# Loads issued in order of need at the start of a fused attention kernel, and a product on zeros in TensorE's first wait

## The diff under test

SyncE now waits for the q part of w0 before it issues the v part and then w1; it waits for w1 before w2. From pair 3 on, each pair's weights are waited for and a set of constants follows behind them: wo0 and the masks behind pair 3, the rows behind 4, a1 behind 5, a2 and the turned ctx behind 6, a3 behind 7. ScalarE rounds w2 after q of pair 1 was copied instead of ahead of the first exponentials, and GpSimd takes w2's remainder behind the normalization of unit 0. TensorE runs one fp32 product on zeros, 256 columns, ahead of its wait for ctx's remainder.

```diff
             sp.dma_start(col[:], cols).then_inc(col_loaded, 16)
+            sp.wait_ge(w_first_loaded[0], 16)
+            load_first(2)
             load_w(1)
-            load_first(2)
             sp.dma_start(ident[:], ident_in).then_inc(ident_loaded, 16)
+            sp.wait_ge(w_loaded[1], 16)
             load_w(2)
-            sp.dma_start(mask_in1.rearrange("p b t -> p (b t)"),
-                         mask1.broadcast_to([P, B * TOK])).then_inc(mask1_loaded, 16)
-            sp.dma_start(mask_in2[:].rearrange("p b t -> p (b t)"),
-                         mask2.broadcast_to([P, B * TOK])).then_inc(mask2_loaded, 16)
-            sp.dma_start(row[:], rows.broadcast_to([P, N_ROWS])).then_inc(row_loaded, 16)
-            sp.dma_start(wo0[:], wo0_t).then_inc(wo0_loaded, 16)
-            for b in range(B):
-                sp.dma_start(h_t[:, b, :, 0:TOK], ctx_t[b].rearrange("c f t -> f c t")).then_inc(ctx_loaded, 16)
-            later = [(a1_w, wa1, wa1_loaded), (a2_w, wa2, wa2_loaded), (a3_w, wa3, wa3_loaded)]
+            later = {3: [(wo0, wo0_t, wo0_loaded)], 4: [(row, rows.broadcast_to([P, N_ROWS]), row_loaded)],
+                     5: [(a1_w, wa1, wa1_loaded)], 6: [(a2_w, wa2, wa2_loaded)], 7: [(a3_w, wa3, wa3_loaded)]}
             for m in range(RAW, PAIRS):
                 bank, before = USES[f"v0_{m - RAW}_{B - 1}"]
                 sp.wait_ge(w_ready[bank], before + 1)
                 load_w(m)
-                if later and m % 2 == 1:
-                    dst, src, loaded = later.pop(0)
+                sp.wait_ge(w_loaded[m % RAW], 16 * (m // RAW + (m % RAW > 0)))
+                for dst, src, loaded in later[m]:
                     sp.dma_start(dst[:], src).then_inc(loaded, 16)
-            for dst, src, loaded in later:
-                sp.dma_start(dst[:], src).then_inc(loaded, 16)
+                if m == RAW:
+                    ...
+                if m == PAIRS - 2:
+                    ...
@@ tensor
+            def stay_awake(columns):
+                pe.matmul(ps_s[:, 0, 0, 0:columns], zeros[:, 0:P], zeros[:, 0:columns], start=True, stop=True)
@@ piece0
                         if m == 0 and t % 3 == 0:
+                            if s == 1 and c == 0 and what == "q":
+                                stay_awake(LEN)
                             pe.wait_ge(z_split, s + 1)
@@ scalar
             round_w(1)
-            round_w(2)
             exps0(0)
             copy_q0(1)
+            round_w(2)
             copy_k0(1)
@@ gpsimd
             split_w(1)
-            split_w(2)
             normalize(0)
             for n in range(TAIL + 2):
+                if n == 0:
+                    split_w(2)
                 normalize(n + 1)
```

More of the change, by code:

```diff
@@ L365, in _ @@
                 load_w(m)
-                if later and m % 2 == 1:
-                    dst, src, loaded = later.pop(0)
+                sp.wait_ge(w_loaded[m % RAW], 16 * (m // RAW + (m % RAW > 0)))
+                for dst, src, loaded in later[m]:
                     sp.dma_start(dst[:], src).then_inc(loaded, 16)
-            for dst, src, loaded in later:
-                sp.dma_start(dst[:], src).then_inc(loaded, 16)
+                if m == RAW:
+                    sp.dma_start(mask_in1.rearrange("p b t -> p (b t)"),
+                                 mask1.broadcast_to([P, B * TOK])).then_inc(mask1_loaded, 16)
+                    sp.dma_start(mask_in2[:].rearrange("p b t -> p (b t)"),
+                                 mask2.broadcast_to([P, B * TOK])).then_inc(mask2_loaded, 16)
+                if m == PAIRS - 2:
+                    for b in range(B):
+                        sp.dma_start(h_t[:, b, :, 0:TOK], ctx_t[b].rearrange("c f t -> f c t")).then_inc(ctx_loaded, 16)
             sp.dma_start(amask[:], mask3.rearrange("b l s -> l b s")).then_inc(amask_loaded, 16)
@@ L506, in _ @@
             for _ in range(3):
-                pe.matmul(ps_s[:, 0, 0, :], zeros[:, 0:P], zeros, start=True, stop=True)
+                stay_awake(B * LEN)
             piece0("q", 0)
```

## The program it belongs to

```python
# x, ctx: (16, 128, 256); 16 heads of 64; columns 0:128 use weight set 0, 128:256 set 1
for i in range(2):
    h = einsum('od,bdl->bol', Wqkv[i], x[:, :, s:e])
    h = h + einsum('od,bdl->bol', Winj[i], ctx[:, :, s:e])
q, k, v = split(concatenate(chunks, 2), 3, axis=1)
prob = softmax(einsum('bndi,bndj->bnij', q + r_w_bias, k) * 0.125)
x = layernorm(Wo @ einsum('bnij,bndj->bndi', prob, v) + bo + x)
# then: cross attention with a key mask + MLP; cross attention + MLP; grouped-query attention
```

## Baseline

| what | value |
|---|---|
| time, median of 3 runs | 255.65 us (255.53 to 256.04) |
| profiled execution | 256.72 us, span 254.9 us on its slowest core |
| spans of the 8 cores | 252.5 to 254.9 us, granted clock 0.972 to 0.989 |
| PE busy | 232.1 us, 91% of the span |
| DVE / ACT / POOL busy | 63% / 58% / 33% |
| share of the chain that ended last | PE 75%, DVE 15%, ACT 4%, DMA 3% |
| issues on SyncE | x 0.73, w0 part q 1.22, ctx 1.72, w0 part k 2.19, columns 2.70, w1 3.17, w0 part v 3.64, w2 6.07 us |
| a pair's weights (768 KB), issue to landing | 3.7 / 7.1 / 9.8 us (min / median / max of all weight loads); 6.6 us the median of the seven whole pairs |
| DMA share in 9 to 12 us | 1.01 |

### Profiler output for the unedited kernel

The page is one execution under the profiler, slowest core; times in us unless marked ns, Lnnn a source line. Parts: engine busy times, 40 slices in busy tenths (PEclk is TensorE's granted clock), DMA queues, the critical chain, the costliest instruction groups (busy, mean ns, idle before and its releaser), DMA issues.

```text
span 254.9 us, 5358 instructions; the slowest of 8 cores (252.5 to 254.9 us)
## 1 busy us (share of the span) xinstructions
PE 232.1 (91%) x2122; PEld 188.8 (74%) x2122; DVE 160.2 (63%) x308; ACT 148.4 (58%) x412; POOL 84.2 (33%) x76
## 2 busy tenths in 40 slices
PE   7599999999999999899999999999989999787661
PEld 2498888878888788797878788787749788655550
DVE  2238566455666453357998961837793449999943
ACT  3248476576766645326755686036659159989910
POOL 6044274744637414420300228676020301000101
PEclk9679999999999999999999999999999999999995
DMA  5999519406200000000993000000000000000000
GB/s 129 286 360 324 156 17 254 129 16 171 90 0 3 0 4 0 3 0 0 269 278 118 1 3 3 0 0 3 0 1 3 0 3 0 4 0 3 0 23 21
DMA packets 4696, 17.02 MB, mean 67 GB/s; under 512 B 704, under 2 KB 2496, under 8 KB 4032
## 3 DMA queue, kind: packets, MB, share of 16 engines
q1 hardware_dynamic: 4672, 16.68, 22.0%
HBM read 16.42 MB, written 0.26 MB: 65 GB/s over the span
## 4 chain that ended last, share of the span: by engine, by line
PE 75%; DVE 15%; ACT 4%; DMA 3%; issue 2%; SPq 0%; POOLq 0%; ACTq 0%; POOL 0%; DVEq 0%
PE ps_w L416 11%; PE ps_t L477 6%; PE ps_w L428 6%; PE ps_s L607 6%; PE ps_s L445 6%; PE ps_t L467 6%; PE ps_t L568 4%; DVE probs L1083 4%; PE ps_w L660 4%; DVE negmax L1091 3%; PE ps_w L669 3%; PE ps_s L622 3%; PE ps_s L669 3%; DMA z_raw<-ctx_dram 3%; PE ps_w L499 3%; DVE sums_inv L1098 2%
## 5 line engine op out<-in xcount | busy, mean ns | idle before, releaser
L1535 ACT ACTIVATE probs<-probs,negmax 128x128 f32<-128x128 f32 (+1 forms) x128 | 44.0, 418 | 15.4 <-DVE negmax L1091 15.1
L1702 POOL TENSOR_TENSOR probs<-probs,rsum 128x1024 f32<-128x1024 f32 (+1 forms) x16 | 29.4, 1840 | 40.2 <-DVE rsum L954 39.5
L1484 ACT ACTIVATE probs<-ps_s,negmax 128x256 f32<-128x256 f32 x64 | 29.6, 480 | 2.1 <-DVE negmax L959 1.8
L1542 ACT COPY pt<-ps_t 128x512 f32<-128x512 f32 x40 | 21.6, 582 | 13.9 <-PE ps_t L568 13.6
L1098 DVE RECIPROCAL sums_inv<-ps_s 64x128 f32<-64x128 f32 (+1 forms) x20 | 19.1, 956 | 15.3 <-PE ps_s L624 7.5
L1091 DVE TENSOR_REDUCE negmax<-probs 128x4 f32<-128x512 f32 (+1 forms) x40 | 26.6, 673 | 0.6
L416 PE MATMUL ps_w<-z_hi,w_hi 128*128 128x256 f32 x64 | 20.6, 322 | 3.4 <-DVE z_lo L980 3.0
L568 PE MATMUL ps_t<-ident,probs 128*128 128x128 f32 x160 | 21.9, 277 | 0.6 <-ACT probs L1535 0.6
L568 PEld LDWEIGHTS ps_t<-ident,probs 128*128 128x128 f32 x160 | 17.9, 141 | 4.8 <-issue 2.4
L1083 DVE SCALAR_TENSOR_TENSOR probs<-ps_s,mask_t 128x512 f32<-128x512 f32 x24 | 16.4, 683 | 6.6 <-PE ps_s L700 3.8
L1692 POOL TENSOR_TENSOR w_lo<-w_raw,w_hi 128x1024 fp32r<-128x1024 f32 x7 | 16.6, 2371 | 11.5 <-ACT w_hi L1463 11.5
(11 more groups left out here) (165 smaller groups left out, 531.6 us busy)
## 6 DMA issues: line engine op xcount, KB each, us to landing
w_raw<-w_dram SPq DMA_DIRECT2D x7, 768.0 KB, 6.6
m_w<-wm_dram SPq DMA_DIRECT2D x2, 2048.0 KB, 13.6
a_w<-wa_dram SPq DMA_DIRECT2D x2, 1024.0 KB, 10.6
row<-rows_dram SPq DMA_DIRECT2D x1, 1376.0 KB, 12.6
w_raw<-w_dram SPq DMA_DIRECT2D x3, 256.0 KB, 7.7
a_w<-wa_dram SPq DMA_DIRECT2D x1, 704.0 KB, 8.5
wo<-wo_t_dram SPq DMA_DIRECT2D x1, 512.0 KB, 13.0
z_raw<-x_dram SPq DMA_DIRECT2D x1, 256.0 KB, 2.8
```

The costliest lines, as they stand in the source:

```text
L1484: ins = nc.scalar.activation(probs[:, slot, j * LEN:(j + 1) * LEN], ps_s[:, n % 2, h, it * LEN:(it + 1) * LEN], ACT.Exp, bias=negmax[:, sl ...
L1535: ins = nc.scalar.activation(part, part, ACT.Exp, bias=negmax[:, n % 4, j:j + 1], scale=1.0)
L1702: nc.gpsimd.tensor_tensor(pv, pv, rsum[:, n % 4, first:4].unsqueeze(2).broadcast_to(list(pv.shape)), ALU.mult).then_inc(probs_ready, 1)
```

## Forecast, written ahead of the run

The prediction took ctx's load to bound the start, with TensorE gapless from 23 us to layer 0's end. Terms 1.8 + 2.4 - 0.3 gave about 3.9 us saved, so 251.7 us, range 249.9 to 253.8.

## On the chip

The edit saved 1.1% of the run time.

| | before | changed |
|---|---|---|
| time, median of 4 runs each | 255.85 us (255.53 to 256.67) | 253.03 us (252.43 to 253.89) |
| profiled execution, time and span | 256.72, 254.9 us | 252.43, 250.6 us |
| spans of the 8 cores | 252.5 to 254.9 us | 249.4 to 250.6 us |
| PE busy | 232.1 us | 230.2 us |
| ctx's rounding on ScalarE starts, mean / latest core | 7.79 / 8.64 us | 7.00 / 7.61 us |

The ratio of the changed kernel to the kernel before is 0.9888 (95% interval 0.985 to 0.9926): 2.8 us faster by the medians. The two profiled executions lie further apart than that (4.3 us of time), because the one of before (256.72 us) was longer than all four timed runs of its kernel and the changed one was the shortest of its four; the start of layer 0 is the same stretch of work in both and moved by 2.9 us in the mean of the eight cores.

The account below looks back on a forecast made before the run.

Parts of the forecast that it names:

- ctx lands 1.8 us sooner with w1 held: At the start, before the first scores: without w1 sharing the queues, ctx should land near 6.8 us, 1.8 us sooner.
- the first scores, put at 13.3 us: In the start of layer 0: scores of pair 0 should begin near 13.3 us instead of 17.5.
- The clock holds, worth 2.4 us: TensorE at ctx's products: shorter wait and product on zeros hold the clock, giving 2.2 us there, about 0.2 on v products.
- layer 0 runs without a gap behind 23 us: TensorE from 23 us to layer 0's end: no gap, so savings before the first turned probabilities reach the end nearly whole.
- w1 comes later and costs 0.3 us: w1's split before TensorE wants it at 15.3 us: later issue ends it at 15.5 to 16 us, 0.3 us lost.
- The first normalization follows the scores: Behind the first scores: the first normalization, at 21.95 us before, follows the scores and moves with them.
- The constants are needed late and cost nothing: Loads of constants on the queues: needed tens of microseconds later, so they cost nothing.
- the forecast's way to the slower side: Early loads: w1 lands at 15 us, w2 past 22, TensorE waits, the clock falls: 256.5 us; slower given 0.05.

## Review

### Why the prediction was right in direction and range, and 1.3 us too low

The forecast was 251.7 us with a range of 249.9 to 253.8 us; the kernel took 253.03 us. The gain was 2.8 us instead of 3.9 us; the forecast counted from a time before of 255.65 us, and the median of the four runs is 255.85 us.

**The main cause.** The start of the kernel, up to the first turned probabilities, got shorter: they came at 22.00 us in the mean of the cores (23.09 us on the latest) before, and at 19.12 us (19.73 us) after. From there to the end the cores took 231.7 us in the mean before and 231.1 us after, so the lead reached the end. Of the 2.9 us in the mean, 2.3 us lie ahead of the first scores, where ctx came sooner and the clock held, and 0.6 us behind them, where TensorE no longer stands idle ahead of the first turned probabilities. Taken out one at a time, three parts cost time. Without the product on zeros in TensorE's wait the changed kernel took 254.6 us (ratio to the kernel before 0.993, against 0.9888 with it). Without holding w1 it took 254.3 us (0.9937; likely, as its runs overlap those of the changed kernel). With the constants issued behind w2 as before it took 262.1 us (1.0221). The other parts (w2 held, the v part of w0 ahead of w1, the new order on ScalarE and GpSimd) were not taken out by themselves.

**"ctx lands 1.8 us sooner with w1 held": right in kind, too large.** ctx's rounding started at 7.00 us in the mean and 7.61 us on the latest core, against 7.79 and 8.64 us: 0.8 and 1.0 us sooner. Even this is in part the luck of one execution. In the three profiles with w1 held (the changed kernel, the one without the product on zeros, the one with the constants behind w2) the means were 7.00, 7.22 and 7.21 us; in the five with w1 issued at 3.2 or 3.7 us they were 7.37 to 7.79 us. By these holding w1 brings ctx 0.4 us sooner in the mean. The estimate took the rate of the first transfers and asked for ctx to be there by 6.8 us; two of the eight cores (6.00 and 6.44 us) were that early, and two of the kernel before were too (6.77 and 6.84 us). This is the mis-sized term: the first scores, put at 13.3 us, began at 14.16 us on the slowest core.

**"The clock holds, worth 2.4 us": right on the core it was worked out on, not on all.** All eight cores of the changed kernel show a granted clock of 1.00 from 8 to 16 us, where seven of the eight had shown 0.57 to 0.93 before: in 9 to 12 us the slowest core was at 0.50, the lower of the two levels, 1.2 GHz of 2.4, after TensorE had idled 3.0 us. At the lower level 21 products took 4.86 us, at full clock 24 took 3.1 us. With the product taken out five cores lost the clock again and the kernel took 1.6 us longer. Over all eight profiles of this case the clock stayed at 1.00 from 8 to 16 us on 33 of 40 cores with the product and on 6 of 24 without it. The Trainium skill, TensorE: Matmul & The Clock Gate, section "HAM oscillation — how this bites in real kernels", says that a wait for a DMA between groups of products sends TensorE back to the low clock; the seven cores of the kernel before that lost the clock agree, and the eighth, which waited only 0.68 us for ctx, kept it.

**Where the two sizes were off together: one core stood for eight.** The sum was worked out on the slowest core of one profile, which had the latest ctx (8.64 us) and the low clock for longest. Another core of the kernel before kept its clock and started its turned probabilities at 20.94 us, yet ended at 254.5 us, only 0.4 us sooner: its TensorE stood still for 1.6 us when ScalarE waited for w3. So the step that layer 0 runs without a gap behind 23 us held on the slowest core and failed on four others (0.2 to 1.6 us). The mean of the start moved by 2.9 us in the profiles and the mean span over the runs from 252.7 to 250.5 us, 2.2 us. What a slowest core gains is capped by the cores that were slow for another reason.

**"w1 comes later and costs 0.3 us": right in kind, near in size.** On the slowest core w1's rounding started at 13.13 us, and TensorE was at q of pair 1 at 16.78 us, 0.57 us late. Two other cores were late by 0.28 and 0.56 us, five not at all.

**"The first normalization follows the scores": it came 0.5 us sooner than that.** The sum put this at nothing. In the kernel before, VectorE's half of the first normalization ran beside GpSimd's remainder of w2 and took 1.34 us, and TensorE stood idle for 0.51 us ahead of the first turned probabilities of the slowest core (0.6 us in the mean). With w2's remainder put behind the normalization the half took 0.69 us and no core has the gap. So in the mean the first scores came 2.3 us sooner and the first turned probabilities 2.9 us. The new order was not run by itself. But in the four kernels that have it the instruction took 0.69 us on all 32 cores, without a gap; in the four with the old order it took 1.06 to 1.88 us on 30 of 32 cores, with a gap on the same 30, and 0.69 us without one on the two whose GpSimd had ended w2's remainder by then.

**"The constants are needed late and cost nothing": right for their new place, and blind to their old one.** The prediction asked only when the constants are read, not what queues behind them. In the kernel before, on four cores ScalarE waited 0.8 to 2.2 us for w3, which landed there 15 to 17 us after its issue, behind masks, rows, wo0 and the turned ctx. That is a second limit right behind the first. The product on zeros alone, which brought the first turned probabilities forward by 0.9 us in the mean of one profile, gained nothing in the time (ratio 1.0038, 0.9994 to 1.0083), and with the constants moved as well it took 255.0 us. That w3 took its gain is likely, and not shown. Moving the constants alone gave 0.9 us (0.9966, 0.9925 to 1.0008). Holding w1 and w2 with the constants left behind w2 pushes w3 out to 18 us from issue to landing, stops TensorE for 6.6 us and lowers its clock: 262.1 us. The Trainium skill, DMA: Bandwidth & Descriptors, section "Queues, rings and completion order", says that everything SyncE issues goes onto one row of rings, and that each ring is consumed in order. By this w3 has to queue behind the constants issued ahead of it, and the trace agrees, with its 17.96 us against 6.0 us for w3 in the changed kernel, where no constants of the later layers stand ahead of it. So the forecast's way to the slower side, loads that wait for one another until a later pair is late, exists, but it goes through w3 and the constants, and moving these is what closed it.

**A term that was not in the sum: the v part of w0.** The change also issues it ahead of w1. With the constants moved and the product on zeros but w1 ahead of the v part, the kernel took 255.0 us, and TensorE waited 0.7 to 1.6 us for that part on six of its cores. Once the clock holds, TensorE reaches the v products sooner than this load. In the changed kernel no core waits for it. What it is worth by itself was not measured.

### What to carry to other kernels

Ask of each load not only when it is read, but which load queues behind it and when that one is read: constants that nobody needs for tens of microseconds cost 9 us here once they were issued late and still ahead of the next weights. Look for the second limit before pricing the removal of the first, on all cores and not on the slowest alone, because the same edit can measure as nothing by itself (the product on zeros in the kernel before) and as 1.6 us once the other limits are gone. Look also at what an engine does beside another: an order that only moved GpSimd's work made an instruction of VectorE half as long. Where TensorE waits a microsecond or two for a load that can't come sooner, a product whose result nobody reads can keep its clock; here it did so on most cores, not on all.

### What the runs showed of the hardware

- VectorE's 128x512 product of the first normalization took 0.69 us while GpSimd was idle, and 1.34 us (core 5 of the kernel before) and 1.87 us (core 4) while GpSimd ran a 128x1024 subtraction of about 2.4 us; it ended some 0.5 us after that subtraction did.
- Idle time alone does not tell whether the clock falls. Without the product on zeros, cores with 1.04 to 1.71 us of idle time ahead of ctx's products lost it, and one with 2.74 us kept it; with the product, a core with 2.71 us kept it and one with 2.74 us lost it. With the product 33 of 40 cores kept it from 8 to 16 us, without it 6 of 24: fewer lose it, but it is no guarantee. With w1 held and the product, as in the changed kernel, 15 of 16 kept it; the one that did not is in the kernel with the constants behind w2, after 1.88 us of idle time.
- The last 50 us have a loss of their own that the change does not touch. Two of the changed kernel's cores (mean clock 0.92 from 200 to 251 us, 0.95 to 0.97 on the others) took 231.8 us from the first turned probabilities to the end, the others 230.8 to 231.0 us.
- A load that was issued earlier is not safe from one issued later. ctx was issued ahead of w1 at 1.72 us in every kernel, and still its rounding started at 7.37 to 7.79 us in the mean of the five profiles in which w1 followed at 3.2 or 3.7 us, and at 7.00 to 7.22 us in the three in which w1 was held.
